# Layer 0: TensorE products with zero weights between the steps of the local layers' q and k chain and of their norms

## The diff under test

A tile of 128 x 128 bf16 zeros is added, which VectorE clears once. A product of these zeros with the bf16 normed input (512 columns) goes to the bank of the attention's output projection. Ahead of the first projection into that bank the product starts and stops a group of its own; behind it, it adds zeros to the running sum. One such product stands in each of seven steps of the q and k chain, ahead of TensorE's wait for the squares, and three stand behind each of the three parts of the norm, ahead of the switch to the other lane. Over both local layers this makes 14 and 18 products, 32 in all. TensorE's attention program waits for the cleared tile once.

```diff
--- before.py
+++ after.py
@@ -420,6 +420,7 @@
         self.inv = s.sb("inv", [P, self.STATS])
         self.s_ps = [s.psum(f"att_s{i}", [P, T]) for i in range(2)]
         self.o_ps, self.y_ps = s.psum("att_o", [P, T]), s.psum("att_y", [P, T])
+        self.zeros, self.zeros_set, self.started = s.sb("att_zeros", [P, P], BF16), s.sem("zeros_set"), False
         (self.bias_ready, self.proj_ready, self.proj_copied, self.rotated, self.qk_ready, self.v_ready,
          self.s_ready, self.s_copied, self.shifted, self.e_ready, self.summed_act, self.summed_dve, self.inv_ready,
          self.scaled, self.o_ready, self.o_copied, self.y_ready, self.dve_done) = (
@@ -461,6 +462,7 @@
         wb, xn = self.k.w, self.k.xnb
         n = 0
         self.k.need(pe, "att_qk")
+        pe.wait_ge(self.zeros_set, 1)
 
         def product(lhs, rhs):
             nonlocal n
@@ -510,8 +512,15 @@
             yield
         yield
 
+    def keep(self, pe, n):
+
+
+        for _ in range(n):
+            pe.matmul(self.y_ps[:, :], self.zeros[:, :], self.k.xnb[:, :], start=not self.started, stop=not self.started)
+
     def output(self, pe, c):
 
+        self.started = True
         pe.wait_ge(self.o_copied, c + 1)
         pe.matmul(self.y_ps[:, :], self.k.w("wo")[:, c * P:(c + 1) * P], self.heads[:, c, :],
                   start=(c == 0), stop=(c == C0 - 1)).then_inc(self.y_ready, 1)
@@ -569,6 +578,7 @@
         k, wb = self.k, self.k.w
         done = Chain(dve, self.dve_done)
         bias, rot = self.bias, self.rot
+        dve.memset(self.zeros[:, :], 0.0).then_inc(self.zeros_set, 1)
         k.need(dve, "att_qk")
         for i, name in enumerate(("bq", "bqp", "bk", "bkp")):
             dve.tensor_copy(bias[:, i * C0:(i + 1) * C0], wb(name)).then_inc(self.bias_ready, 1)
@@ -699,7 +709,8 @@
 
     COSTS = ([2.0] + [2.6] * (NQ + 2) + [2.6] * (NT + 1) + [1.0] + [2.0] * NG + [3.0] * 5 + [1.0, 3.0] + [4.0] * 3 + [4, 4, 4, 2.0])
 
-    def __init__(self, k, s, l, u, before):
+    def __init__(self, k, s, l, u, before, keep):
+        self.keep = keep
         self.k, self.l, self.u, self.before = k, l, u, before
         self.nm, self.tot = (s.sb(f"loc{l}_{n}", [P, self.NG, self.GH]) for n in ("nm", "tot"))
         (self.hs_ready, self.p_ready, self.sq_ready, self.s_ready, self.m_ready, self.t1_ready, self.m_used, self.summed,
@@ -733,6 +744,7 @@
         self.k.need(pe, "local")
         pe.wait_ge(self.hs_ready, 1)
         yield
+        keep = self.keep
 
 
         for j in range(self.NQ + 1):
@@ -743,6 +755,8 @@
                 pe.matmul(bank[j % 2], wq[:, j * P:(j + 1) * P], u.hs[:, :], start=True, stop=True).then_inc(self.p_ready, 1)
             n = j - 1
             if n >= 0:
+                if n:
+                    keep(pe, 1)
                 pe.wait_ge(self.sq_ready, n + 1)
                 if n:
                     pe.wait_ge(self.summed, n)
@@ -830,7 +844,15 @@
                             start=(c == 0), stop=(c == CL - 1))
         ins.then_inc(self.wo_ready, 1)
         yield
-        yield from self.norm.tensor(pe)
+        self.norm.tensor_mean(pe)
+        keep(pe, 3)
+        yield
+        self.norm.tensor_var(pe)
+        keep(pe, 3)
+        yield
+        self.norm.tensor_spread(pe)
+        keep(pe, 3)
+        yield
 
         w1, w2 = w(f"w1{l}"), w(f"w2{l}")
         pe.wait_ge(self.norm.ready, self.norm.parts)
@@ -1040,7 +1062,7 @@
         att, u, added = Attention(k, s), LocalBuffers(k, s), s.sem("added")
         layers, before = [], None
         for l in range(DEPTH):
-            layers.append(LocalLayer(k, s, l, u, before))
+            layers.append(LocalLayer(k, s, l, u, before, att.keep))
             before = layers[-1].y_ready
         norm = InputNorm(k, s, u, att)
 
```

## What the kernel has to compute

```python
x = L0_attn_input_embeds
xn = _layernorm(x, axis=-1)
x = x + _L0_attn_ref(xn, ...) + _L0_ffn_ref(xn, ...)

# inside _L0_ffn_ref, twice (DEPTH = 2, HEADS = 8, DIM_HEAD = 64, WINDOW = 64)
def _layer(x, wqkv, qs, ksc, wo, lg, lb, w1, b1, w2, b2):
    h = shift_token(x)
    qkv = h @ wqkv
    q, k, v = jnp.split(qkv, 3, axis=-1)
    ...
    q = l2norm(q) * qs
    k = l2norm(k) * ksc
    q, k = rotary_xpos(q, k)
    o = local_attention(q, k, v)
    ...
    x = x + o @ wo
    h = shift_token(x)
    mu = h.mean(-1, keepdims=True)
    var = h.var(-1, keepdims=True)
    h = (h - mu) / jnp.sqrt(var + 1e-05) * lg + lb
    h = h @ w1 + b1
    a, g = jnp.split(h, 2, axis=-1)
    h = a * jax.nn.gelu(g, approximate=False)
    x = x + h @ w2 + b2
    return x
```

## Baseline

| what | value |
|---|---|
| device time, 3 runs | 673.65 us median (667.45, 673.65, 687.94) |
| the profiled execution's own time | 667.74 us |
| its span on the slowest core | 665.9 us |
| spans of the 8 cores | 659.3 to 665.9 us |
| mean granted TensorE clock of the cores | 0.894 to 0.923 |
| PE, DVE, ACT, POOL busy | 575.0, 487.8, 340.3, 275.9 us |

### One profiled run, no edit

How to read it: one execution, slowest core, us unless ns; L and a number is a source line. 1 busy time by engine, 2 the same in 40 slices (tenths; PEclk the granted TensorE clock), 3 DMA queues, 4 the chain that set the end, 5 groups by cost and what they waited for, 6 DMA issues and landing times. The chain is left out here.

```text
span 665.9 us, 7071 instructions; the slowest of 8 cores (659.3 to 665.9 us)
## 1 busy us (share of the span) xinstructions
PE 575.0 (86%) x1887; PEld 260.8 (39%) x1887; DVE 487.8 (73%) x980; ACT 340.3 (51%) x715; POOL 275.9 (41%) x268
## 2 busy tenths in 40 slices
PE   5878788898987988779999998998989889797985
PEld 2444343333543443344444544334552234232431
DVE  3798887657868788456778562695737799999994
ACT  0446688574567797323241212645615878646510
POOL 0472235333973454200000000331121499999994
PEclk9897697868986799897999999999997789989987
DMA  8950002221122124150131100000040246444330
GB/s 236 359 189 0 1 0 49 47 49 40 38 58 49 32 41 81 32 176 1 48 94 48 47 1 0 0 1 0 1 126 0 68 62 100 92 126 69 73 49 16
DMA packets 43271, 41.66 MB, mean 63 GB/s; under 512 B 35776, under 2 KB 36032, under 8 KB 42592
## 3 DMA queue, kind: packets, MB, share of 16 engines
q1 hardware_dynamic: 43232, 41.21, 25.4%
HBM read 32.48 MB, written 0.33 MB: 49 GB/s over the span
## 5 line engine op out<-in xcount | busy, mean ns | idle before, releaser
L2327 DVE TENSOR_TENSOR_SCAN s_ss_st<-s_ss_da,s_banks 128x512 f32<-128x512 f32 x64 | 74.5, 1205 | 0.8
L563 POOL TENSOR_SCALAR s_exps<-s_exps,s_inv 128x512 bf16<-128x512 bf16 x64 | 45.1, 712 | 59.4 <-DVE s_inv L633 59.4
L875 POOL TENSOR_TENSOR s_loc_work<-s_loc_work,s_loc_tot 128x384 f32<-128x384 f32 x32 | 27.9, 872 | 51.4 <-DVE s_loc_tot L1009 51.4
L616 DVE TENSOR_SCALAR_CACHE_REDUCE s_scores<-s_att_s 128x512 bf16<-128x512 f32 x64 | 43.5, 680 | 5.6 <-PE s_att_s L508 5.5
L284 POOL TENSOR_TENSOR s_sc_n_rstd<-s_sc_n_var,held_pack 128x4 f32<-128x4 f32 x3 | 3.0, 1007 | 99.8 <-DVE s_sc_n_var L278 99.8
L539 ACT ACTIVATE s_exps<-s_scores 128x512 bf16<-128x512 bf16 x64 | 39.8, 622 | 6.8 <-DVE s_scores L619 6.4
L2365 POOL TENSOR_TENSOR s_ss_hc<-s_ss_st,s_ss_cs 128x512 f32<-128x512 f32 x32 | 41.0, 1281 | 5.0 <-DVE s_ss_st L2327 4.6
L2487 PE MATMUL s_banks<-s_hid,s_experts 128*128 128x512 f32 x64 | 33.6, 651 | 8.6 <-DVE s_norm_cen L2549 8.6
L1412 DVE TENSOR_TENSOR s_hid<-s_gate,s_u_ps 128x512 f32<-128x512 f32 x32 | 22.0, 686 | 25.1 <-PE s_u_ps L1331 22.1
L549 ACT ACTIVATE s_junk_act<-s_exps 128x512 bf16<-128x512 bf16 x64 | 39.6, 618 | 0.1
L2370 POOL TENSOR_TENSOR s_ss_hc<-s_ss_st,s_ss_cs 128x512 f32<-128x512 f32 x31 | 39.4, 1271 | 0.0
(11 more groups left out here) (478 smaller groups left out, 1376.4 us busy)
## 6 DMA issues: line engine op xcount, KB each, us to landing
s_ss_cs<-held_c SPq DMA_DIRECT2D x32, 256.0 KB, 4.4
s_experts<-in_moe SPq DMA_DIRECT2D x8, 768.0 KB, 5.1
held_pack<-in_pack SPq DMA_DIRECT2D x1, 4947.5 KB, 39.9
s_experts<-in_moe SPq DMA_DIRECT2D x8, 512.0 KB, 6.3
held_pack_early<-in_pack_early SPq DMA_DIRECT2D x1, 3050.0 KB, 26.5
held_pack_early<-in_pack_early SPq DMA_DIRECT2D x1, 1357.0 KB, 9.1
held_packb<-in_packb SPq DMA_DIRECT2D x1, 1320.2 KB, 14.6
held_pack_early<-in_pack_early SPq DMA_DIRECT2D x1, 1024.0 KB, 17.2
```

The lines of the kernel that those rows point to most:

```text
L563: pool.tensor_scalar(row, row, self.stat(self.inv, u), 1.0, ALU.mult, ALU.mult).then_inc(self.scaled, 1)
L616: dve.tensor_scalar(row, self.s_ps[u % 2][:, :], 1.0, MASKED, ALU.mult, ALU.max, accum_out=top).then_inc(self.s_copied, 1)
L2327: dve.tensor_tensor_scan(self.st[:, r, c, way], self.da[:, u % self.DEEP, c, way], self.dbu[:, c, way], 0.0, ALU.mult, ALU.add).then_inc(s ...
```

## A guess before measuring

VectorE was taken to limit the first q and k chain, TensorE and GpSimd the second. Terms +1.8 + 3 - 3 gave about +2 us: predicted 671 us, range 660 to 681.

## On the chip

Change in run time: -0.53%.

| | before | after |
|---|---|---|
| device time, median of 23 runs each | 667.96 us | 665.98 us |
| ratio of after to before | | 0.9947, 95% interval 0.9926 to 0.9967 |
| the profiled execution's own time | 667.74 us | 662.07 us |
| spans of the 8 cores | 659.3 to 665.9 us | 657.6 to 660.3 us |
| mean granted TensorE clock of the cores | 0.894 to 0.923 | 0.917 to 0.924 |

The change made the kernel 0.5% faster, about 3.5 us.

The account below looks back on a forecast made before the run.

Parts of the forecast that it names:

- The products in the first q and k chain: First local layer's q and k chain: seven products fit into TensorE's waits, 0.83 us free per window, and cost nothing.
- The seven in the second chain: Second local layer's q and k chain, TensorE and GpSimd full: seven products add about 1.8 us; no clock given back.
- The 18 products in the norms: Both norms: products cost 4.7 to 8.6 us, roughly half falling into TensorE's idle time, so about +3 us.
- The clock kept up in the norms: Both norms: products keep the clock up after idle stretches; 4 to 5 us and about 1 us, taken as -3 us.
- The first norm's low stretch: Around the first norm and feed-forward, ten microseconds: keeping the clock up would give about 4 to 5 us.
- The sum ended at the edge of layer 0: Chains and norms of the local layers: +1.8 + 3 - 3, about +2 us, no difference that counts.
- its way to the other side: Spreading and feed-forward behind chains and norms: clock holds, half-speed work halves over some 30 us; near 657 us, chance 0.06.

## Looking back

### Why the prediction was wrong

The prediction was 671 us, about +2 us on balance and no difference that counts. The measured time, 665.98 us, lies in its range of 660 to 681, which is 21 us wide, but the change was a gain of 0.5% (ratio 0.9947, interval 0.9926 to 0.9967), where a small loss was forecast. The 671 us are also not the 673.65 us of before plus 2; no base is given from which the sum leads there. They are 3 us above the median of 667.96 us that 23 executions of the kernel before gave.

The main cause of the gain: three products behind each part of the second local layer's norm, nine of the 32. They shorten TensorE's idle time ahead of the norm's last part, the spread, from 2.36 us to between 1.12 and 1.34 us, the clock no longer falls to half behind it (at about 269 us), and the low stretch that used to follow at about 300 us, in layer 1, is gone with it. The three stages from the second norm's scaling (its last step on VectorE) to the end of the experts of layer 1 took 123.1 us before and 119.3 us after. With the 14 chain products alone they took 123.5 us and the kernel 1.0021 (0.9984 to 1.0057) of before. With only the nine products of the second norm they took 119.2 us and the kernel 0.9952 (0.9906 to 0.9998) of before. Over all traces, and counting the cores whose clock shows only the levels 1.00 and 0.50, none of the 22 with these nine products has a low stretch at 269 us or at 300 us; of the 24 without them all have the first and 20 the second. That the fall at 300 us hangs on the one at 269 us is argued from these counts and not shown. Four of the 24 have the first alone, and four other cores with the nine products, whose clock stood at 0.81 from about 275 us on, have the second alone.

Step by step:

- The products in the first q and k chain were taken as free, since VectorE is the limit there: right. With the tile cleared ahead of VectorE's input norm, the chain with its seven products took 39.4 us from its first VectorE instruction, 39.3 us before.
- The seven in the second chain were priced at +1.8 us, at a clock that is already full: about right in size, but part of it is clock. The chain took 33.2 us against 31.5 before (+1.7). With the norms' products alone it took 32.2 us, so the chain's products account for 1.0 us. The clock was not full at its start: on core 6 it was at half from 156.8 to 160.2 us before, and from 154.7 to 161.6 us after; the three cores of the kernel before that had the longer stretch took 32.1 to 32.3 us too. From the first norm to the second the change stands at +0.4 us, so this cost did not reach the end as a whole.
- The 18 products in the norms were priced at about 3 us: wrong. The stage up to the second norm's scaling took 132.5 us with the products and 132.4 us with none in the norms; the stage up to the first norm's, 83.4 and 83.3. The products run inside waits such as that for GpSimd's power, and where the clock stays up they are paid at 0.27 us each (three in 0.81 us). The prediction charged half of them to the path without looking at the gap in which each stands.
- The clock kept up in the norms was to give 3 us back: the mechanism was right and the place was wrong. In layer 0 behind the second norm it gave 0.9 us, about the 1 us that the prediction named. The first norm's low stretch, for which it reckoned 4 to 5 us and took half, also went away with the chain products alone, so the norm's products were not needed for it; the stage up to there gained 1.4 us in the whole change.
- The sum ended at the edge of layer 0: this is the step that decided. Layer 0 indeed ends where it did, 284.4 against 284.2 us. But 0.8 us were gained on the way to the first expert of layer 1 and 2.1 us over the experts, in instructions that nobody touched, since the low stretch at about 300 us fell away. The prediction had the thought that the clock might also hold behind the places with products, as its way to the other side, but only for places in layer 0, and there it came to 657 us, 14 less than its forecast, where the runs show about 4.
- The wait for the cleared tile was overlooked. It costs 2.1 us at the end of the first chain (54.3 against 52.2 us with the tile cleared first). With it out of the way the kernel took 0.9887 (0.9823 to 0.9952) of before.

What stays open: the rest behind the experts took 268.5 us before and 266.0 after, but 265.8 to 266.8 in every other kernel tried, with and without products, one that merely waited among them. So these 2.5 us of the profiled executions are not shown to come from the products. Without them the two traces differ by 2.8 us, with them by 5.3; the measured 3.5 us lies between. Open too is what decides about the clock at 300 us where the second norm has no products: one core of the kernel before, two of a kernel with the wait and no product, and one of a kernel that only began layer 1 some 1.1 us later ran through it at the full clock.

### What to carry to other kernels

In these runs a low stretch of TensorE's clock went with the idle time ahead of it, but not with that alone, and with one removed another was gone 30 us behind it, in code that was not touched: compare the clock over the whole span, core by core, and sum past the edge of the changed stage. Filler products are cheap where the engine waits anyway (nine in one norm took the three stages behind them from 123.1 to 119.2 us, what all 32 did); the 14 in the q and k chains alone brought no gain. Look where a helper's own set-up stands in its engine's order: clearing one small tile (0.11 us) behind another lane's wait held TensorE back by about 3 us, of which 2.1 us were left at the end of the first chain.

### What the runs showed of the hardware

The same instructions with the same idle times ran once at half and once at the full clock. In one and the same execution of the kernel before, core 6 and core 3 both had the low stretch at 268 to 273 us, and the last idle times of TensorE ahead of the first expert's second projection were 1.65, 0.45 and 0.78 us on core 6 and 1.66, 0.45 and 0.78 us on core 3. Then the clock fell to 0.50 on core 6, from 300.2 to 307.0 us, and stayed at 1.00 on core 3. In the kernel after, core 6 had 1.64, 0.45 and 0.78 us there and 1.00 too. So the length of the idle times just ahead does not decide alone. The moment at which they come may be the rest of it; no run sets it by itself. The Trainium skill, page "TensorE: Matmul & The Clock Gate", section "What's actually happening", says that the periods over which the chip watches TensorE's activity run freely and are not reset when a kernel starts. The traces agree with it as far as they go: cores with the same idle times differ in the clock at 300 us.

In the traces of the change all eight cores, although their layer 0 ended up to 2.6 us apart (282.9 to 285.5 us), show nearly the same low stretches at the same points of the program, and spans of 657.6 to 660.3 us. The kernel before had several patterns and spans of 659.3 to 665.9 us. The slowest core sets the time, but the narrower spread is little of the gain in these two traces: the mean span fell by 5.3 us and the slowest by 5.6.
